# First feed-forward of a gated two-layer network: products in PSUM, high parts on ScalarE, down projection one expert behind

## The edit

Three PSUM banks for gate and up become six, one for each tile, and hidden tiles and down weights become double. VectorE writes the product back over the up part in PSUM; ScalarE makes the high part from there and VectorE the low part. The down projection of expert e-1 is run after gate and up of tiles 0 and 1 of expert e. Each of its two banks is evicted whole, one by ScalarE and one by VectorE, into `y0_rows`, and four transfers per expert, issued on SyncE among the weight loads, place them in `yh`; the last expert writes `yh` as before. Semaphores of the stage become its own.

```diff
@@ -108,10 +108,15 @@
         place[0] = phase
         silu = sb("silu", [P, 2, PIECE])
         prod = sb("prod", [P, 2, PIECE])
+        silu0 = silu[:].rearrange("p b (c n) -> p (b c) n", n=S)
         first_hid = place[0]
-        first_hid_hi = sb("first_hid_hi", [P, M0, S], F32R)
-        first_hid_lo = sb("first_hid_lo", [P, M0, S], F32R)
+        hid0_hi = [sb("hid0_hi_even", [P, M0, S], F32R)]
+        hid0_lo = [sb("hid0_lo_even", [P, M0, S], F32R)]
         assert place[0] == first_ffn_end
+        hid0_hi.append(sb("hid0_hi_odd", [P, M0, S], F32R))
+        hid0_lo.append(sb("hid0_lo_odd", [P, M0, S], F32R))
+        y0_rows = sb("y0_rows", [P, 2, HALVES, D])
+        assert place[0] <= first_ffn_end + (4 * HALVES * D + KT * PT * S) * 4
         place[0] = first_hid
         hid_hi = sb("hid_hi", [P, FT, CAP], F32R)
         hid_lo = sb("hid_lo", [P, FT, CAP], F32R)
...
@@ -348,19 +356,31 @@
                     sp.wait_ge(lo2_first, 2 * (e - 1) + j)
                 sp.dma_start(raw[:, M0 + j, :], w_first[e, M0 + j]).then_inc(raw_in[M0 + j], 16)
+            def place_outputs(e):
+
+                part, i = divmod(e, P // C0)
+                sp.wait_ge(y0_kept, 2 * e + 4)
+                for j in range(P // C0):
+                    sp.dma_start(yh[i * C0:(i + 1) * C0, j::P // C0, part * D:(part + 1) * D],
+                                 y0_rows[j * C0:(j + 1) * C0, e % 2, :, :]).then_inc(y0_moved, 16)
+
             for m in range(M0):
                 gate_up_load(1, m)
-            with sp.Fori(0, E0 - 2) as e:
+            for e in range(E0 - 2):
                 for m in range(M0):
                     if m < 3:
                         down_load(e + 1, m)
                     gate_up_load(e + 2, m)
+                    if m == 3 and e > 0:
+                        place_outputs(e - 1)
             for j in range(3):
                 down_load(E0 - 1, j)
+            place_outputs(E0 - 3)
             for m in range(M0):
                 sp.wait_ge(lo13, M0 * (E0 - 1) + m + 1)
                 sp.dma_start(raw[:, m, :], w_second[0, m]).then_inc(raw_in[m], 16)
+            place_outputs(E0 - 2)
             sp.wait_ge(x_new, B)
             for w in (Q, V, O):
...
@@ -613,23 +633,26 @@
                     shared_gate_up(0, 3)
                     route_logits(g, B - 1)
-            def first_layer(e):
-
-                for m in range(M0):
-                    pe.wait_ge(hi13, M0 * e + m + 1)
-                    pe.wait_ge(lo13, M0 * e + m + 1)
-                    pe.wait_ge(gu_free, M0 * e + m + 1)
-                    for gu in range(1 if m == 0 else 2):
-                        for kt in range(KT):
-                            c = kt * (P if m == 0 else 2 * P) + gu * P
-                            rhs = [a[:, kt, :].rearrange("p (b s) -> p b s", s=S)[:, :, bass.ds(e * C0, C0)] for a in (act_hi, act_lo)]
-                            last = mm3(banks[2 + m % 3][:, gu * S:(gu + 1) * S], w_hi[:, m, c:c + P], w_lo[:, m, c:c + P],
-                                       rhs[0], rhs[1], kt == 0, kt == KT - 1)
-                    last.then_inc(gu_psum, 1)
-                pe.wait_ge(y0_done, 2 * e + 2)
+            def first_gate_up(e, m):
+
+                pe.wait_ge(hi13, M0 * e + m + 1)
+                pe.wait_ge(lo13, M0 * e + m + 1)
+                pe.wait_ge(hid0_ready, M0 * e + m + 1)
+                for gu in range(1 if m == 0 else 2):
+                    for kt in range(KT):
+                        c = kt * (P if m == 0 else 2 * P) + gu * P
+                        rhs = [a[:, kt, :].rearrange("p (b s) -> p b s", s=S)[:, :, bass.ds(e * C0, C0)] for a in (act_hi, act_lo)]
+                        last = mm3(banks[m][:, gu * S:(gu + 1) * S], w_hi[:, m, c:c + P], w_lo[:, m, c:c + P],
+                                   rhs[0], rhs[1], kt == 0, kt == KT - 1)
+                last.then_inc(gu0_psum, 1)
+
+            def first_down(e, par):
+
+                pe.wait_ge(y0_kept, 2 * e + 2)
                 for k in range(M0):
                     j, c = k // 2, k % 2 * D
-                    pe.wait_ge(hid_ready, hid_count(M0 * e + k))
+                    w = M0 + 3 * par + j
+                    pe.wait_ge(hid0_ready, M0 * (e + 1) + k + 1)
                     if k % 2 == 0:
                         pe.wait_ge(hi2, 3 * e + j + 1)
                         if j == 0:
...
@@ -637,9 +660,16 @@
                         else:
                             pe.wait_ge(lo2_first, 2 * e + j)
                     for h in range(HALVES):
-                        last = mm3(bank_p[h][:, 0:D], first_hid_hi[:, k, h * P:(h + 1) * P], first_hid_lo[:, k, h * P:(h + 1) * P],
-                                   w_hi[:, M0 + j, c:c + D], w_lo[:, M0 + j, c:c + D], k == 0, k == M0 - 1)
+                        last = mm3(bank_p[h][:, 0:D], hid0_hi[par][:, k, h * P:(h + 1) * P], hid0_lo[par][:, k, h * P:(h + 1) * P],
+                                   w_hi[:, w, c:c + D], w_lo[:, w, c:c + D], k == 0, k == M0 - 1)
                 last.then_inc(y0_psum, 1)
+
+            def first_layer(e, par, before_it):
+
+                for m in range(M0):
+                    first_gate_up(e, m)
+                    if m == 1 and before_it:
+                        first_down(e - 1, 1 - par)
             def gate_up(n, f, width, rhs_hi, rhs_lo):
...
@@ -729,8 +759,12 @@
             pe.wait_ge(lo_ready, B)
             pe.wait_ge(hi_ready, B)
             pe.wait_ge(kt_ready, 2)
-            with pe.Fori(0, E0) as e:
-                first_layer(e)
+            first_layer(0, 0, False)
+            with pe.Fori(0, E0 // 2 - 1) as pair:
+                first_layer(2 * pair + 1, 1, True)
+                first_layer(2 * pair + 2, 0, True)
+            first_layer(E0 - 1, 1, True)
+            first_down(E0 - 1, 1)
             attention(1)
             for f in range(4, FT):
...
@@ -926,20 +960,43 @@
                 act.wait_ge(gu_free, n + 2)
                 nc.scalar.activation(silu[0:rows_n, buf, 0:width], src, ACT.Silu).then_inc(silu_done, 1)
-            def first_layer(e, i, part):
+            def first_silu(e, m):
+
+                n = M0 * e + m
+                rows_n = 64 if m == 0 else P
+                act.wait_ge(gu0_psum, n + 1)
+                act.wait_ge(prod0_done, n + 1)
+                nc.scalar.activation(silu0[0:rows_n, m % 4, :], banks[m][0:rows_n, 0:S], ACT.Silu).then_inc(silu0_done, 1)
+
+            def first_high(e, par, m):
+
+                act.wait_ge(prod0_done, M0 * e + m + 5)
+                up = banks[m][64:P, 0:S] if m == 0 else banks[m][:, S:2 * S]
+                nc.scalar.activation(hid0_hi[par][0:64 if m == 0 else P, m, :], up, ACT.Copy).then_inc(hid0_high, 1)
+
+            def first_layer(e, par, before_it):
                 for m in range(M0):
-                    src = banks[2 + m % 3]
-                    silu_of(M0 * e + m, m % 2, src[0:64, 0:S] if m == 0 else src[:, 0:S], 64 if m == 0 else P, S)
+                    first_silu(e, m)
+                    if m > 0:
+                        first_high(e, par, m - 1)
                     if m < 3:
-                        split2(M0 + m, e + 1, M0 + m)
+                        split2(M0 + m, e + 1, M0 + 3 * par + m)
                     split13(m, e + 2, m)
-
-                act.wait_ge(y0_psum, e + 1)
+                    if m == 1 and before_it:
+                        act.wait_ge(y0_psum, e)
+                        if not (isinstance(e, int) and e < 3):
+                            act.wait_ge(y0_moved, 64 * (e - 2))
+                        nc.scalar.activation(y0_rows[:, 1 - par, 0, :], bank_p[0][:, 0:D], ACT.Identity,
+                                             scale=tanh_gate[:, 2:3]).then_inc(y0_kept, 1)
+                first_high(e, par, M0 - 1)
+
+            def last_outputs():
+
+                act.wait_ge(y0_psum, E0)
                 for j in range(B // HALVES):
-                    last = nc.scalar.activation(
-                        yh[i * C0:(i + 1) * C0, j, bass.ds(part * D, D)], bank_p[0][j * C0:(j + 1) * C0, 0:D],
-                        ACT.Identity, scale=tanh_gate[j * C0:(j + 1) * C0, 2:3])
+                    last = nc.scalar.activation(yh[P - C0:P, j, D:2 * D], bank_p[0][j * C0:(j + 1) * C0, 0:D],
+                                                ACT.Identity, scale=tanh_gate[j * C0:(j + 1) * C0, 2:3])
                     if j == 0:
                         last.then_inc(y0_first, 1)
                 last.then_inc(y0_done, 1)
...
@@ -982,10 +1039,14 @@
             nc.scalar.activation(tanh_gate[:], gate[:], ACT.Tanh).then_inc(tanh_done, 1)
             attention(0)
             act.wait_ge(zero_out, 16 * B)
-            per = E0 // HALVES
-            with act.Fori(0, HALVES) as part:
-                for i in range(per):
-                    first_layer(per * part + i, i, part)
+            first_layer(0, 0, False)
+            first_layer(1, 1, True)
+            first_layer(2, 0, True)
```

(97 more changed lines are left out.)

## What the kernel has to compute

```python
x = x + tanh(g_xattn[0]) * L0_xattn(layernorm(x), ctx_1024, ...)
# first feed-forward: D_FF = 704, N_EXPERTS = 8, C = 256 // 8
xe = layernorm(x).reshape(B, E, C, D)
gate = einsum('becd,edf->becf', xe, w1)
up = einsum('becd,edf->becf', xe, w3)
h = silu(gate) * up
x = x + tanh(g_ffn[0]) * einsum('becf,efd->becd', h, w2).reshape(B, T, D)
x = x + tanh(g_xattn[1]) * L1_xattn(layernorm(x), ctx_1024, ctx_1024, ...)
x = x + tanh(g_ffn[1]) * L1_ffn(layernorm(x), ...)   # routed, top 2 of 7, and a shared expert
```

## The kernel as it stood

| | before |
|---|---|
| three runs | 1088.89, 1094.4, 1092.85 us; median 1092.85 us |
| profiled execution, span | 1084.2 us |
| busy over the span | PE 86%, VectorE 71%, GpSimd 48%, ScalarE 34% |
| first feed-forward | 186.0 to 333.8 us |
| ScalarE busy there | 69.14 us; silu of a full tile 376 ns, split of a weight 624 ns |
| VectorE's product of a full tile there | 409 ns |
| evictions to `yh` there | VectorE 32 x 480 ns, ScalarE 32 x 467 ns |
| transfers there | 122 GB/s, 39% of the engines |

### Profiler output for the unedited kernel

One profiled execution on the slowest core, in us unless ns is written; L12 is line 12 of the kernel. 1 busy time (PEld: TensorE's weight loads), 2 busy tenths in 40 slices (PEclk: granted clock), 3 DMA queues, 4 the chain that ended last, 5 costly groups with the idle time before them and its releaser, 6 DMA issues.

```text
span 1084.2 us, 17578 instructions
## 1 busy us (share of the span) xinstructions
PE 927.4 (86%) x5464; PEld 815.0 (75%) x5464; DVE 768.7 (71%) x1375; ACT 368.4 (34%) x773; POOL 517.0 (48%) x479
## 2 busy tenths in 40 slices
PE   5888887787876879888773999999999999999758
PEld 3666666787874657666562789999999999998637
DVE  4899995978785899998731666758494949475237
ACT  2454453454442444445210232323241414132001
POOL 5667664646362866664567223223142424131740
PEclk9999999988886999999996899999999999999859
DMA  5321112443431000001211232314141413040321
GB/s 181 123 66 38 61 32 85 129 132 126 135 116 31 16 11 10 10 12 43 78 64 59 65 102 65 122 57 135 40 141 36 135 42 129 21 124 29 93 82 59
DMA packets 74860, 82.27 MB, mean 76 GB/s; under 512 B 33902, under 2 KB 47666, under 8 KB 74692
## 3 DMA queue, kind: packets, MB, share of 16 engines
q1 hardware_dynamic: 71748, 74.30, 22.0%
q0 software_dynamic: 3072, 7.46, 2.3%
HBM read 64.57 MB, written 18.10 MB: 76 GB/s over the span
## 4 chain that ended last, share of the span: by engine, by line
PE 47%; DVE 24%; issue 15%; another core or an unknown queue 4%; ACT 4%; POOL 3%; DMA 2%; DVEq 1%; ACTq 0%; SPq 0%; POOLq 0%
PE score L241 9%; PE score L242 8%; PE score L243 8%; PE bank_p L241 5%; DVE total L1084 5%; PE bank_p L243 5%; PE bank_p L242 5%; DVE xn L1039 4%; DVE mx L1075 4%; DVE stats L1014 2%; DVE prob L1079 2%; DMA raw<-w_second_d 2%; DVE prod L1214 1%; PE bank L496 1%
## 5 line engine op out<-in xcount | busy, mean ns | idle before, releaser
L1496 POOL TENSOR_TENSOR w_lo<-raw,w_hi 128x512 fp32r<-128x512 f32 x158 | 211.5, 1350 | 342.8 <-ACT w_hi L772 223.1
L927 ACT ACTIVATE silu<-score 128x366 f32<-128x366 f32 (+3 forms) x192 | 90.8, 473 | 426.3 <-PE score L243 315.8
L1214 DVE TENSOR_TENSOR prod<-silu,score 128x366 f32<-128x366 f32 (+3 forms) x192 | 101.1, 527 | 81.3 <-ACT silu L927 65.3
L241 PE MATMUL score<-xe_hi,w_hi 128*128 128x366 f32 x448 | 149.6, 334 | 2.3 <-DVE prod L1214 2.0
L242 PE MATMUL score<-xe_lo,w_hi 128*128 128x366 f32 x448 | 148.4, 331 | 0.0
L243 PE MATMUL score<-xe_hi,w_lo 128*128 128x366 f32 x448 | 147.1, 328 | 0.0
L241 PE MATMUL score<-act_hi,w_hi 128*128 (+1 forms) x304 | 109.0, 358 | 35.4 <-issue 22.9
L241 PE MATMUL bank_p<-w_hi,hid_hi 128*122 128x256 f32 (+1 forms) x464 | 131.6, 284 | 4.0 <-issue 2.0
L243 PE MATMUL bank_p<-w_hi,hid_lo 128*122 128x256 f32 (+1 forms) x464 | 130.4, 281 | 2.3 <-issue 2.3
L242 PE MATMUL bank_p<-w_lo,hid_hi 128*122 128x256 f32 (+1 forms) x464 | 130.3, 281 | 1.2 <-issue 1.2
L1486 POOL TENSOR_TENSOR prob<-prob,recip 128x616 f32<-128x616 f32 x64 | 96.6, 1511 | 66.0 <-DVE recip L1086 65.9
(11 more groups left out here) (141 smaller groups left out, 1941.6 us busy)
## 6 DMA issues: line engine op xcount, KB each, us to landing
raw<-w_second_d SPq DMA_DIRECT2D x108, 256.0 KB, 5.8
raw<-w_first_d SPq DMA_DIRECT2D x72, 256.0 KB, 3.1
slots_in<-yh SPq DMA_DIRECT2D x8, 640.5 KB, 3.1
yh<-slots_in SPq DMA_DIRECT2D x7, 732.0 KB
slots_out<-yh SPq DMA_DIRECT2D x7, 732.0 KB
v_blk<-values SPq DMA_DIRECT2D x256, 5.0 KB, 1.9
wa<-attn_w_d SPq DMA_DIRECT2D x8, 256.0 KB, 5.1
residual<-x_d SPq DMA_DIRECT2D x1, 1792.0 KB, 9.7
```

The costliest lines, as they stand in the source:

```text
L241: nc.tensor.matmul(o, a_hi, b_hi, start=start, stop=False)
L927: nc.scalar.activation(silu[0:rows_n, buf, 0:width], src, ACT.Silu).then_inc(silu_done, 1)
L1214: nc.vector.tensor_tensor(prod[0:rows_n, buf, 0:width], silu[0:rows_n, buf, 0:width], up, ALU.mult).then_inc(gu_free, 1)
L1496: return nc.gpsimd.tensor_tensor(w_lo[:, at, :], raw[:, slot_f, :], w_hi[:, at, :].bitcast(F32), ALU.subtract)
```

## A guess before measuring

TensorE at full clock was to bound the first feed-forward, 12.2 us per expert: 7.9 us, seven periods of 12.2 plus 0.8 (91), and 7 make 106 in place of 147.8, saving 42 us: 1051 us, range 1039 to 1068.

## On the chip

New time over old: 0.9587, so faster.

The kernel after the change took 1045.68 us (median of four runs, 1041.38 to 1047.57) beside 1090.87 us before; the ratio is 0.9587, interval 0.9559 to 0.9615, a gain of 45 us. The forecast was 1051 us, range 1039 to 1068.

A forecast was written before the change was run, and what follows sets the result against it.

The forecast's parts named there:

- first step: First feed-forward: the later down projection takes TensorE's wait behind the last low part, the missing 6 us per expert, off the path.
- missing 6 us: First feed-forward: an expert took 18.5 us against 12.2 of products; the rest was called a wait behind the last low part.
- The forecast's sum: First feed-forward: 7.9 us, seven periods of 12.2 plus 0.8 (91), and 7, giving 106 in place of 147.8 us.
- 14.6 falling to 9.3 us per expert: VectorE in the first feed-forward: casts go to ScalarE and four evictions become one, leaving about 9.3 us per expert.
- The clock: First feed-forward: TensorE's granted clock, averaging 0.87, returns to near 1.00 once TensorE paces the stage.
- strongest rival: First feed-forward: output transfers and mid-expert waits add some 6.5 us, period 18.7, time about 1095 us; chance of slower 0.03.

## Afterwards

### Why the prediction was right in size and wrong in its first step

**The measured outcome.** 1045.68 us, against a forecast of 1051 (1039 to 1068). The change shortens the first feed-forward from 149.2 to 102.1 us, and the main cause is that VectorE's work there fell from 116.6 to 54.2 us, so that TensorE no longer waits for its low parts (27.8 us in all before, no row after). With the casts back on VectorE and the product back in SBUF, and everything else of the change kept, VectorE had 108.2 us, the stage took 129.9 us and the kernel 1069.68 us: 24 of the 45 us were gone. With the down projection put back as well, the kernel took 1077.66 us, another 8; the remaining 12 or so belong to the rest of the change (banks, double tiles, whole evictions, transfers), which was not taken apart beside a loaded VectorE.

**The step that failed.** The forecast said that TensorE's missing 6 us per expert is a wait behind the last low part, and that the change takes it off the path by putting two tiles of the next expert ahead of the down projection. With the down projection put back behind its own expert and all else kept, the stage took 101.9 us, the same, and the kernel 1039.12 us. Once VectorE has room, the low parts are there when the down projection comes, and the list of waits shows no row of TensorE. The later place was worth something where VectorE was loaded, with casts and SBUF product back: 129.9 against 138.4 us of the stage, and 1069.68 against 1077.66 us. The forecast's sum takes TensorE's products at full clock and doesn't depend on which step takes the wait away, so its number is no support for the later place.

**VectorE's work was mis-sized.** The forecast had 14.6 falling to 9.3 us per expert, by taking the casts and three evictions off. It fell to 6.8 (54.2 / 8). What it left out is that the instructions VectorE kept became shorter: the weight subtraction from 1698 to 813 ns and the low part from 720 to 418 (the weight subtraction kept its operands in SBUF and was shortened by when it runs, as the last section shows). Before, an instruction with all its operands in SBUF took longer while GpSimd subtracted: a cast 1.37 us beside it and 0.28 alone, a low part 1.18 and 0.41. No run took GpSimd's subtractions away; that they draw VectorE's out is read from the times in the trace and from the run that follows.

That the place of the operands and not the number of instructions makes this was shown by the cast left on VectorE but read from PSUM. This kernel differs from that of 1069.68 us only in where the product lies; with as many casts and low parts the cast took 412 ns, VectorE 68.8 us, the stage 102.1 us and the kernel 1046.91 us. Either half gives most of it: with the high part on ScalarE but the product in SBUF, VectorE had 76.3 us, the stage took 106.6 us, 4.5 more than after the change, and the kernel 1047.05 us.

The Trainium skill's page "SBUF — State Buffer", section "SBUF: two separate sides", says that GpSimd and VectorE share a port pair held for a whole instruction, and that a VectorE instruction needs it in a 2-port mode or, against a GpSimd instruction that reads SBUF, with two SBUF inputs; the same section says that an fp32 copy from SBUF to SBUF runs in such a mode. The trace agrees in which instructions stretch (cast, low part and weight subtraction: 1.37, 1.18 and 1.76 us beside GpSimd before) and which don't (the product with one input in PSUM, 0.40).

**The clock.** The forecast let TensorE's granted clock return to 1.00 once TensorE is full. It did: 1.00 between 210 and 270 us with TensorE busy throughout, 0.85 in the same stretch before, with 46.85 us of work in 60. The forecast called all of the 6 us that an expert took beyond its products a wait for the low part. The rows bear out about 3.5 (27.8 / 8); TensorE was busy 119.7 us where eight times 12.2 is 98, so the greater part of the rest is products that followed each other more slowly, at a mean granted clock of 0.86.

**The sum.** Forecast: 106 us for the stage, with 0.8 us per expert for waits between engines. Measured: 102.1, a period of 12.3 us against 12.2 of products, so the waits cost 0.1. The stage gave 47.1 us where 42 were expected; the median time moved by 45.2. The two profiled executions differ by 38.4, as the part outside the stage was 8.7 us longer after the change.

**The other side.** The forecast's strongest rival was that the new output transfers, queued among the weight loads, and the waits of ScalarE and VectorE for the down projection would cost 6.5 us per expert. Both are there: 28 such transfers, and in the stage VectorE waits 15.5 us and ScalarE 12.3 us in all for the down projection's results. With a period of 12.3 us they didn't reach TensorE. By its own terms (7.9 + 7 x 18.7 + 7 = 146 us for the stage) the rival gives about 1091 us, and not the 1095 that was stated.

**What stays open.** The share of the single evictions and transfers wasn't run alone; with casts, product and down projection all back, the kernel took 1077.66 us, against 1090.11 us for the kernel before in the runs taken beside it. With three banks in place of six the stage was 109.4 us, while the time, 1047.37 us, can't be told from that with six. Why the part outside the stage varies by 10 us between profiles was not tried.

### What to carry to other kernels

When the main engine waits for another one, first see how long that engine's instructions take beside its neighbours, and price the load by their durations alone as well as under contention. Here a cast that reads its product from PSUM kept 0.41 us beside GpSimd, where the same cast from SBUF took up to 1.42. Reordering the main engine paid while the other engine's work per round was near or above its own 12.2 us: 8.5 us of the stage with VectorE at 12.6 to 13.5 us per expert, nothing at 6.7.

### What the runs showed that was not expected

When an instruction starts counts as well as where its operands lie. VectorE's weight subtraction has both inputs in SBUF before and after the change, and its mean still fell from 1698 to 813 ns. Before, 15 of the 16 took 1.76 to 1.78 us. After, the first of each expert lies in a pause of GpSimd and takes 0.68 us, and the second, beside GpSimd, takes only 0.94 or 0.95:

```profile
232.55 0.68 DVE L1323 TENSOR_TENSOR w_lo<-raw,w_hi 128x512 fp32r<-128x512 f32 x1
...
234.13 0.95 DVE L1323 TENSOR_TENSOR w_lo<-raw,w_hi 128x512 fp32r<-128x512 f32 x1
...
233.23 9.25 POOL L1581 TENSOR_TENSOR w_lo<-raw,w_hi 128x512 fp32r<-128x512 f32 x7 [2.92 <-ACT w_hi L802]
```

Why the second is drawn out less than before was not tried. In the kernel with casts and product back the first of each expert took 0.67 to 0.69 us and the second 1.75 to 1.78, as in the first row here:

```profile
242.86 1.78 DVE L1323 TENSOR_TENSOR w_lo<-raw,w_hi 128x512 fp32r<-128x512 f32 x1
...
251.53 0.41 DVE L1303 TENSOR_TENSOR hid_lo_even<-prod,hid_hi_even 64x256 fp32r<-64x256 f32 x1
251.87 0.28 DVE L1297 CAST hid_hi_even<-prod 128x256 fp32r<-128x256 f32 x1
...
245.98 4.13 POOL L1581 TENSOR_TENSOR w_lo<-raw,w_hi 128x512 fp32r<-128x512 f32 x3 [0.19 <-ACT w_hi L807]
255.86 1.72 POOL L1581 TENSOR_TENSOR w_lo<-raw,w_hi 128x512 fp32r<-128x512 f32 x1 [5.75 <-ACT w_hi L803]
```

(the timeline of that kernel, VectorE and GpSimd: the short ones lie in GpSimd's pause from 250.1 to 255.9 us). GpSimd itself lost less: 1420 ns for its subtraction before, 1354 after.
